# Queries projected one head earlier and rotated inside the softmax, in the first attention of a five-stage tower

## The chip, the cores and the metric

The kernel runs on one core of one Trainium2 chip. The metric is device time in microseconds (us), lower being better. Five engines work side by side, each through its own list of instructions: TensorE (PE for matmuls, PEld for weight loads), VectorE (DVE), ScalarE (ACT), GpSimd (POOL) and SyncE (SP, which issues transfers). They wait for one another through semaphores.

## The reference

Five stages follow one another over 16 images: a token mixer, a first attention, a feed-forward, a second attention and a mixture of experts, with a layer norm after each of the last four. The change is in the first attention alone, which is, for every image `h` of 256 rows and 512 columns (shapes of one image, from the reference with its settings):

```python
q = (h @ w_q).reshape(b, s, 16, 128).transpose(0, 2, 1, 3)
k = (h @ w_k).reshape(b, s, 4, 128).transpose(0, 2, 1, 3)
v = (h @ w_v).reshape(b, s, 4, 128).transpose(0, 2, 1, 3)
q = q * cos + rotate_half(q) * sin
k = k * cos + rotate_half(k) * sin
k, v = repeat(k, 4), repeat(v, 4)
scores = q @ k.T / sqrt(128)            # causal, window 256
probs = softmax(scores + bias)
out = (probs @ v).transpose(0, 2, 1, 3).reshape(b, s, 2048) @ w_o
h = layernorm(h + out)
```

## The kernel before

`attention0_loop` is written by hand, engine by engine. `all_images` runs image 0, a loop over images 1 to 14 and image 15, and for each image 18 steps `s` (16 heads and two more in which the last heads drain). In a step every engine does its part of several heads at once, in a fixed order, and all order between engines is in semaphores.

Every product is taken as three matmuls (`mm3`, L430 to L432) of high and low parts, so each operand needs a high part (a ScalarE copy) and a low part (a subtraction).

Step `s` holds, engine by engine:

- TensorE: the scores `sc` of head s (6 matmuls); the product of probabilities and values `oTp` of head s-2 (6); the query projection `proj` of a coming head (12, `queries`); three transposes of the probabilities of head s-1 (`pTp`, L742 to L744); the output product `acc` of head s-2 (6, `output`). The projections go round three PSUM banks.
- VectorE: the masked scores with their row maxima (L959) of head s; the low part of `oTp` (`oTl`, L966) of head s-2; the reciprocal of the sums (L971) and the scaling of the probabilities (L974, two instructions) of head s; the three rotation products (L891, L892 with the sine, L893 with the cosine, `rope`) of a coming head; the low part of the transposed probabilities (`pTl`, L982) of head s-1.
- ScalarE: the high part of the rotated query (`qh`, L771) of head s+1; `oTh` (L795) of head s-2; the exponentials (L800) of head s; `pTh` (L808) of head s-1.
- GpSimd: the sum of the rotation's products (L833) and then the low part of the rotated query (`ql`, L838), both of head s+2.

The waits that matter below: `oTp` of a head waits for `pTl`; `acc` waits for `oTl`; the scores wait for `ql`; the reciprocal waits for the exponentials; `oTl` waits for `oTh`, which waits for `oTp`. The products of a query's rotation lie in one pair of buffers (`turn`), so the sine products of the next head wait until `ql` of the head before is done (`rope_lo`). Between images, `rest` projects the keys 2 and 3, the query of head 0, the values and the query of head 1; in steps 1 and 2 VectorE does the layer norm of the image before (`variance`, L933 to L942, and `normalise`, L947), and in steps 14 and 15 TensorE transposes the next image's rows.

Of the kernel before, what the change touches and what calls it, by code (L numbers as in the profile page):

```python
# [5 lines left out]
ALU = mybir.AluOpType  # L6
# [533 lines left out]
def attention0_loop(nc, m, wq, wk, wv, wo, rope_in, mask_in, ident_in, h0, h1):  # L540
# [101 lines left out]
    @block.tensor  # L642
    def _(pe):
        pe.sem_inc(sc_ready, 2)
        pe.sem_inc(pt_ready, 2)
        for first in (proj_ready, pv_ready, o_done):
            pe.sem_inc(first, 1)
        pe.wait_ge(consts, 64)

        def bank(im, u):  # L650
            pe.wait_ge(proj_used, im.u + (u + 1))
            return proj[u % 3]

        def x_transpose(im, t):
            pe.wait_ge(x_landed, im.i * (16 * ST) + 16 * (t + 1))
            b = bank(im, t)
            for c in range(CD):
                mm = pe.transpose(b[:, c * P:(c + 1) * P], xs[:, c * P:(c + 1) * P], ident[:, :])
            mm.then_inc(proj_ready, 1)

        def keys(im, g):
            b = bank(im, K_UNIT[g])
            if g == 0:
                pe.wait_ge(proj_used, im.u + (3 + ST))
            for c in range(CD):
                mm = mm3(pe, b[:, 0:S], [x[:, c, g * HD:(g + 1) * HD] for x in wk], [x[:, c, :] for x in xT],
                         c == 0, c == CD - 1)
            mm.then_inc(proj_ready, 1)

        def values(im, t):  # L670
            b = bank(im, V_UNIT[t])
            for c in range(CD):
                mm = mm3(pe, b[:, :], [x[:, c, t * P:(t + 1) * P] for x in xT], [x[:, c, :] for x in wv],
                         c == 0, c == CD - 1)
            mm.then_inc(proj_ready, 1)

        def queries(im, h):
            b = bank(im, Q_UNIT[h])
            for c in range(CD):
                mm = mm3(pe, b[:, 0:S], [x[:, c, h * HD:(h + 1) * HD] for x in wq],  # L680
                         [x[:, c, :] for x in xT], c == 0, c == CD - 1)
            mm.then_inc(proj_ready, 1)

        def output(im, h):
            pe.wait_ge(ot_lo, im.n + (h + 2))
            if h == 0:
                pe.wait_ge(ln_var, im.i + 1)
            for t in range(ST):
                mm = mm3(pe, acc[t][:, :], [x[:, t * P:(t + 1) * P] for x in oT], [x[:, h, :] for x in wo],
                         h == 0, h == NH - 1)  # L690
            mm.then_inc(o_done, 1)

        def start(im):
            x_transpose(im, 0)
            x_transpose(im, 1)
            for g in range(2):
                keys(im, g)
            rest(im)

        def rest(im):  # L700
            keys(im, 2)
            keys(im, 3)
            queries(im, 0)
            values(im, 0)
            values(im, 1)
            queries(im, 1)

        def step(im, s, after, before):
            n = im.n
            if head(s):  # L710
                h, g = s, s // REP
                pe.wait_ge(rope_lo, im.r + (NKV + h + 3))
                pe.wait_ge(mx_ready, n + (h + 1))
                qh = q[h % 2]
                mm3(pe, sc[:, 0:P], [x[:, 0:P] for x in qh], [x[:, g, 0:P] for x in kT], True, True)
                mm3(pe, sc[:, P:3 * P], [x[:, P:S] for x in qh], [x[:, g, :] for x in kT], True, True)\
                    .then_inc(sc_ready, 1)
            if head(s - 2):
                h, g = s - 2, (s - 2) // REP
                pe.wait_ge(pt_lo, n + (h + 2))  # L720
                pe.wait_ge(ot_lo, n + (h + 1))
                if h == 0:
                    pe.wait_ge(proj_used, im.u + (4 + V_UNIT[1]))
                mm3(pe, oTp[:, 0:S], [x[:, 0, g * HD:(g + 1) * HD] for x in v], [x[:, 0:S] for x in pT], True,
                    False)
                mm3(pe, oTp[:, P:S], [x[:, 1, g * HD:(g + 1) * HD] for x in v], [x[:, S:3 * P] for x in pT],
                    False, True).then_inc(pv_ready, 1)
            if head(s + 2):
                queries(im, s + 2)
            elif after and s < NH:  # L730
                x_transpose(after, s - (NH - 2))
            elif after and s == NH:
                keys(after, 0)
                keys(after, 1)
            if s == 1 and before:
                output(before, NH - 1)
            if head(s - 1):
                h = s - 1
                pe.wait_ge(p_ready, n + (h + 1))
                pe.wait_ge(pt_lo, n + (h + 1))  # L740
                pr = prob[h % 2]
                pe.transpose(pTp[:, 0:P], pr[:, 0:P], ident[:, :])  # L742
                pe.transpose(pTp[:, P:2 * P], pr[:, P:2 * P], ident[:, :])
                pe.transpose(pTp[:, 2 * P:3 * P], pr[:, 2 * P:3 * P], ident[:, :]).then_inc(pt_ready, 1)  # L744

            if head(s - 2) and not (after and s == NH + 1):
                output(im, s - 2)
            elif after and s == NH + 1:
                rest(after)

        all_images(pe, start, step)
# [127 lines left out]
    def _(dve):  # L879
# [3 lines left out]
        dve.wait_ge(consts, 64)  # L883

        def rope(im, u, r):

            b, (p, p_turned) = proj[u % 3], products(r)
            dve.wait_ge(proj_ready, im.u + (u + 2))

            dve.wait_ge(rope_lo, im.r + (r + (1 if 0 < r <= PAIRED else 2)))  # L890
            dve.tensor_tensor(p_turned[0:64, :], b[64:P, 0:S], sin[0:64, :], ALU.mult)  # L891
            dve.tensor_tensor(p_turned[64:P, :], b[0:64, 0:S], sin[64:P, :], ALU.mult)  # L892
            dve.tensor_tensor(p, b[:, 0:S], cos[:, :], ALU.mult).then_inc(proj_used, 1)  # L893

        def x_split(im, t):
            dve.wait_ge(split_hi, im.i * (2 * ST) + (t + 1))
# [12 lines left out]
        def queries(im, h):  # L909
            rope(im, Q_UNIT[h], NKV + h)  # L910
# [40 lines left out]
        def step(im, s, after, before):  # L951
            n = im.n
            if head(s):
                h = s
                dve.wait_ge(sc_ready, n + (h + 3))
                dve.wait_ge(pt_ready, n + (h + 1))
                carry_wait(dve, dve_passed)
                for t, (a, b) in enumerate(((0, P), (P, 3 * P))):
                    ins = dve.tensor_tensor_reduce(out=prob[h % 2][:, a:b], in0=sc[:, a:b],  # L959
                                                   in1=mask[:, 2 * P - (b - a):2 * P], scale=-SCALE, scalar=BIG,  # L960
                                                   op0=ALU.add, op1=ALU.min, accum_out=mx[:, h % 2, t:t + 1])
                ins.then_inc(mx_ready, 1)
            if head(s - 2):
                h = s - 2
                dve.wait_ge(ot_hi, n + (h + 1))
                dve.tensor_tensor(oT[1][:, :], oTp[:, 0:S], oT[0][:, :].bitcast(F32), ALU.subtract)\  # L966
                   .then_inc(ot_lo, 1)
            if head(s):
                h = s
                dve.wait_ge(ex_ready, n + (h + 1))  # L970
                dve.reciprocal(inv[:, h % 2, :], sums[:, h % 2, :]).then_inc(inv_ready, 1)  # L971
                dve.wait_ge(inv_ready, n + (h + 1))
                for t, (a, b) in enumerate(((0, P), (P, 3 * P))):
                    ins = dve.tensor_scalar(prob[h % 2][:, a:b], prob[h % 2][:, a:b], inv[:, h % 2, t:t + 1],  # L974
                                            None, ALU.mult)
                ins.then_inc(p_ready, 1)
            if head(s + 2):
                queries(im, s + 2)
            if head(s - 1):
                h = s - 1  # L980
                dve.wait_ge(pt_hi, n + (h + 1))
                dve.tensor_tensor(pT[1][:, :], pTp[:, 0:3 * P], pT[0][:, :].bitcast(F32), ALU.subtract)\  # L982
                   .then_inc(pt_lo, 1)
            if s == 1 and before:
                variance(before)
            if s == 2 and before:
                normalise(before)
            if after and s in (NH - 2, NH - 1):
                x_split(after, s - (NH - 2))
            elif after and s == NH:  # L990
                keys(after, 0)
                keys(after, 1)
            elif after and s == NH + 1:
                rest(after)
# [1472 lines left out]
```

## Time and profile before

| | |
|---|---|
| time, median of 3 runs | 3706.67 us (3703.02 to 3706.78) |
| the profiled execution | 3699.43 us, span 3697.6 us |
| busy share of the span: PE, PEld | 82%, 70% |
| busy share: DVE, ACT, POOL | 68%, 43%, 26% |

The span is what the profiler saw of one execution; the sums below are made against that execution. The first attention begins with its keys near 290 us and ends near 1855 us. Shares are averages over five stages with different limits, so a stage is read from its own rows.

### The profile page before, as it was taken

Reading aid. Unit: us, or ns where it says so; the run is one execution under the profiler, and the core shown is the slowest. Engines: PE = TensorE matmul, PEld = TensorE weight load, DVE = VectorE, ACT = ScalarE, POOL = GpSimd, SP = SyncE. Lnnn points to the kernel's source line nnn. Section 1 sums busy time; section 2 is a strip of 40 time slices with the busy share of each in tenths; the row PEclk is TensorE's granted clock in tenths of the full one; section 3 lists DMA queues with packets and bytes.
Section 4 is the critical chain, followed back from the end, with each engine's and each line's share of the span. In section 5 each row is a group of like instructions: output and inputs, shape, how many; then the busy total and the mean of one; then the engine's idle time right before and its main releaser. Section 6 shows DMA issues by size and latency. Waiting matters only on the chain. (4 is left out here: it accounts for less than half of the span.)

```text
span 3697.6 us, 60641 instructions
## 1 busy us (share of the span) xinstructions
PE 3033.5 (82%) x18926; PEld 2602.2 (70%) x18926; DVE 2507.4 (68%) x6815; ACT 1572.4 (43%) x4548; POOL 957.2 (26%) x1195
## 2 busy tenths in 40 slices
PE   4768999999999999999958888889865798888830
PEld 4667888888888888888837777777753577777720
DVE  9975666666666666666657777777745556666635
ACT  5533333333333333334336555555544234444412
POOL 0002333333333333222212221222110612222235
PEclk9999999999999999999969898999987899999965
DMA  2220000000000000000010000000011014455435
GB/s 84 74 98 20 18 18 17 17 17 17 17 17 9 11 17 17 17 17 17 12 55 13 23 23 12 23 23 23 12 64 68 18 34 155 162 178 176 159 120 186
DMA packets 121354, 190.34 MB, mean 51 GB/s; under 512 B 74865, under 2 KB 77554, under 8 KB 115090
## 3 DMA queue, kind: packets, MB, share of 16 engines
q1 hardware_dynamic: 106642, 147.96, 12.1%
q0 software_dynamic: 14592, 41.04, 4.1%
q8 instruction: 43, 0.70, 0.1%
q14 instruction: 77, 0.63, 0.1%
HBM read 131.22 MB, written 57.75 MB: 51 GB/s over the span
## 5 line engine op out<-in xcount | busy, mean ns | idle before, releaser
L833 POOL TENSOR_TENSOR turn<-turn 128x256 f32<-128x256 f32 x272 | 198.6, 730 | 862.3 <-DVE turn L893 862.3
L771 ACT ACTIVATE qh<-turn 128x256 fp32r<-128x256 f32 x240 | 100.4, 418 | 514.0 <-POOL turn L833 511.6
L430 PE MATMUL proj<-xTh,wqh 128*128 128x256 f32 x1024 | 303.7, 297 | 0.0
L432 PE MATMUL proj<-xTh,wql 128*128 128x256 f32 x1024 | 293.8, 287 | 0.0
L431 PE MATMUL proj<-xTl,wqh 128*128 128x256 f32 x1024 | 293.6, 287 | 0.0
L1402 ACT ACTIVATE b_prob<-b_prob,b_mx 128x128 f32<-128x128 f32 (+1 forms) x512 | 227.0, 447 | 51.7 <-DVE b_mx L1580 51.0
L430 PE MATMUL acc<-woh,oTh 128*128 128x512 f32 x512 | 226.0, 441 | 23.6 <-DVE oTl L966 19.5
L800 ACT ACTIVATE prob<-prob,mx 128x128 f32<-128x128 f32 (+1 forms) x512 | 226.2, 445 | 40.0 <-DVE mx L959 40.0
L838 POOL TENSOR_TENSOR ql<-turn,qh 128x256 fp32r<-128x256 f32 x240 | 176.8, 737 | 133.7 <-ACT qh L771 133.7
L1331 PE MATMUL b_oTp<-b_pTh,b_vh 128*128 128x256 f32 (+1 forms) x512 | 162.6, 318 | 58.0 <-DVE b_pTl L1587 57.3
L420 PE MATMUL kps<-vv,s 128*128 128x64 f32 x512 | 136.2, 422 | 87.5 <-DVE s L296 46.1
L966 DVE TENSOR_TENSOR oTl<-oTp,oTh 128x256 fp32r<-128x256 f32 x256 | 108.4, 423 | 140.7 <-ACT oTh L795 139.0
L432 PE MATMUL acc<-woh,oTl 128*128 128x512 f32 x512 | 203.3, 397 | 0.0
L431 PE MATMUL acc<-wol,oTh 128*128 128x512 f32 x512 | 202.3, 395 | 0.0
L431 PEld LDWEIGHTS proj<-xTl,wqh 128*128 128x128 f32 x1024 | 199.7, 195 | 0.6
L430 PEld LDWEIGHTS proj<-xTh,wqh 128*128 128x128 f32 x1024 | 199.3, 195 | 0.6
L432 PEld LDWEIGHTS proj<-xTh,wql 128*128 128x128 f32 x1024 | 199.3, 195 | 0.0
L959 DVE CUSTOM_DVE_ANT_0 prob<-sc,mask 128x128 f32<-128x128 f32 (+1 forms) x512 | 162.2, 354 | 50.2 <-PE sc L432 48.7
L430 PE MATMUL e_gu<-e_xTh,e_wh 128*128 128x512 f32 x496 | 193.2, 389 | 1.5 <-DVE e_xTl L2191 1.5
L431 PE MATMUL e_gu<-e_xTl,e_wh 128*128 128x512 f32 x496 | 193.0, 389 | 0.0
L432 PE MATMUL e_gu<-e_xTh,e_wl 128*128 128x512 f32 x496 | 193.0, 389 | 0.0
L430 PE MATMUL oTp<-pTh,vh 128*128 128x256 f32 (+1 forms) x512 | 153.5, 300 | 44.2 <-DVE pTl L982 38.1
(375 smaller groups left out, 10046.9 us busy)
## 6 DMA issues: line engine op xcount, KB each, us to landing
e_wraw<-in_wexp SPq DMA_DIRECT2D x24, 1536.0 KB, 6.6
ys<-e_yb SPq DMA_DIRECT2D x23, 1024.0 KB, 5.3
h<-kout SPq DMA_DIRECT2D x16, 512.0 KB, 3.9
xs<-h SPq DMA_DIRECT2D x32, 256.0 KB, 3.2
res<-h SPq DMA_DIRECT2D x32, 256.0 KB, 3.7
h<-res SPq DMA_DIRECT2D x16, 512.0 KB, 2.8
b_x<-h SPq DMA_DIRECT2D x16, 512.0 KB, 4.1
h<-b_y SPq DMA_DIRECT2D x16, 512.0 KB, 3.1
```

What stands on the lines that cost most here:

```text
L420: mm = pe.matmul(kps[chunk % 4][:, h, :], s1[chunk % S_BUFS][:, h], vv[n % 2][:, j * HC + h, :], start=True, stop=one)
L430: pe.matmul(out, lhs[0], rhs[0], start=start, stop=False)
L431: pe.matmul(out, lhs[0], rhs[1], start=False, stop=False)
L432: return pe.matmul(out, lhs[1], rhs[0], start=False, stop=stop)
L771: act.activation(q[h % 2][0][:, :], products(NKV + h)[0], ACT.Copy).then_inc(rope_hi, 1)
L800: ins = act.activation(prob[h % 2][:, a:b], prob[h % 2][:, a:b], ACT.Exp, bias=mx[:, h % 2, t:t + 1], scale=-1.0, accum_out=sums[:, h % 2, ...
L833: pool.tensor_tensor(a, a, b, ALU.add).then_inc(rope_sum, 1)
L838: pool.tensor_tensor(lo, products(r)[0], hi.bitcast(F32), ALU.subtract).then_inc(rope_lo, 1)
L959: ins = dve.tensor_tensor_reduce(out=prob[h % 2][:, a:b], in0=sc[:, a:b], in1=mask[:, 2 * P - (b - a):2 * P], scale=-SCALE, scalar=BIG, op ...
L966: dve.tensor_tensor(oT[1][:, :], oTp[:, 0:S], oT[0][:, :].bitcast(F32), ALU.subtract)\
L1331: mm = pe.matmul(o[:, first:S], v[seg.parity][a][:, t, cols], p[b][:, keys], start=r == 0 and t == 0 and n == 0, stop=r == 3 and t == 1 an ...
L1402: ins = act.activation(prob[s % 4][:, a:b], prob[s % 4][:, a:b], ACT.Exp, bias=mx[:, s % 4, t:t + 1], scale=-1.0, accum_out=sums[:, seg.pa ...
```

## The change

TensorE's query projections move one head earlier: step s projects head s+3 where it projected head s+2, the query of head 2 is projected in `rest` behind that of head 1, and step 13 has no projection any more (14 and 15 had none before). VectorE's rotation of head s+2 stays in step s and moves forward in it: it stood behind the scaling; now the two sine products follow the maxima directly, and the cosine product stands between `oTl` and the reciprocal. `rope` is cut in two functions for this. The number of instructions stays, and so do ScalarE's and GpSimd's lists.

```diff
--- before.py
+++ after.py
@@ -704,6 +704,7 @@
             values(im, 0)
             values(im, 1)
             queries(im, 1)
+            queries(im, 2)
 
         def step(im, s, after, before):
             n = im.n
@@ -725,9 +726,9 @@
                     False)
                 mm3(pe, oTp[:, P:S], [x[:, 1, g * HD:(g + 1) * HD] for x in v], [x[:, S:3 * P] for x in pT],
                     False, True).then_inc(pv_ready, 1)
-            if head(s + 2):
-                queries(im, s + 2)
-            elif after and s < NH:
+            if head(s + 3):
+                queries(im, s + 3)
+            elif after and NH - 2 <= s < NH:
                 x_transpose(after, s - (NH - 2))
             elif after and s == NH:
                 keys(after, 0)
@@ -883,14 +884,19 @@
         dve.wait_ge(consts, 64)
 
         def rope(im, u, r):
-
-            b, (p, p_turned) = proj[u % 3], products(r)
+            rope_turned(im, u, r)
+            rope_straight(im, u, r)
+
+        def rope_turned(im, u, r):
+            b, p_turned = proj[u % 3], products(r)[1]
             dve.wait_ge(proj_ready, im.u + (u + 2))
 
             dve.wait_ge(rope_lo, im.r + (r + (1 if 0 < r <= PAIRED else 2)))
             dve.tensor_tensor(p_turned[0:64, :], b[64:P, 0:S], sin[0:64, :], ALU.mult)
             dve.tensor_tensor(p_turned[64:P, :], b[0:64, 0:S], sin[64:P, :], ALU.mult)
-            dve.tensor_tensor(p, b[:, 0:S], cos[:, :], ALU.mult).then_inc(proj_used, 1)
+
+        def rope_straight(im, u, r):
+            dve.tensor_tensor(products(r)[0], proj[u % 3][:, 0:S], cos[:, :], ALU.mult).then_inc(proj_used, 1)
 
         def x_split(im, t):
             dve.wait_ge(split_hi, im.i * (2 * ST) + (t + 1))
@@ -960,11 +966,15 @@
                                                    in1=mask[:, 2 * P - (b - a):2 * P], scale=-SCALE, scalar=BIG,
                                                    op0=ALU.add, op1=ALU.min, accum_out=mx[:, h % 2, t:t + 1])
                 ins.then_inc(mx_ready, 1)
+            if head(s + 2):
+                rope_turned(im, Q_UNIT[s + 2], NKV + s + 2)
             if head(s - 2):
                 h = s - 2
                 dve.wait_ge(ot_hi, n + (h + 1))
                 dve.tensor_tensor(oT[1][:, :], oTp[:, 0:S], oT[0][:, :].bitcast(F32), ALU.subtract)\
                    .then_inc(ot_lo, 1)
+            if head(s + 2):
+                rope_straight(im, Q_UNIT[s + 2], NKV + s + 2)
             if head(s):
                 h = s
                 dve.wait_ge(ex_ready, n + (h + 1))
@@ -974,8 +984,6 @@
                     ins = dve.tensor_scalar(prob[h % 2][:, a:b], prob[h % 2][:, a:b], inv[:, h % 2, t:t + 1],
                                             None, ALU.mult)
                 ins.then_inc(p_ready, 1)
-            if head(s + 2):
-                queries(im, s + 2)
             if head(s - 1):
                 h = s - 1
                 dve.wait_ge(pt_hi, n + (h + 1))
```

The list of VectorE in a step in the middle of an image, behind the maxima. `turn` holds rotation products, `oTl` and `pTl` the low parts, `prob` the probabilities. Before:

```order
L966 TENSOR_TENSOR oTl<-oTp,oTh 128x256
L971 RECIPROCAL inv<-sums 128x2
L974 TENSOR_SCALAR prob<-prob,inv 128x128
L974 TENSOR_SCALAR prob<-prob,inv 128x256
L891 TENSOR_TENSOR turn<-proj,sin 64x256
L892 TENSOR_TENSOR turn<-proj,sin 64x256
L893 TENSOR_TENSOR turn<-proj,cos 128x256
L982 TENSOR_TENSOR pTl<-pTp,pTh 128x384
```

and now:

```order
L895 TENSOR_TENSOR turn<-proj,sin 64x256
L896 TENSOR_TENSOR turn<-proj,sin 64x256
L974 TENSOR_TENSOR oTl<-oTp,oTh 128x256
L899 TENSOR_TENSOR turn<-proj,cos 128x256
L981 RECIPROCAL inv<-sums 128x2
L984 TENSOR_SCALAR prob<-prob,inv 128x128
L984 TENSOR_SCALAR prob<-prob,inv 128x256
L990 TENSOR_TENSOR pTl<-pTp,pTh 128x384
```

Nothing stands between the scaling and `pTl` now; two products stand ahead of `oTl` and three ahead of the reciprocal.

The list of TensorE where an image's first scores stand (`proj0` holds the query of head 1). Before:

```order
L430 MATMUL proj0<-xTh,wqh 128x256
L431 MATMUL proj0<-xTl,wqh 128x256
L432 MATMUL proj0<-xTh,wql 128x256
L430 MATMUL sc<-kTh,qh0 128x128
L431 MATMUL sc<-kTl,qh0 128x128
L432 MATMUL sc<-kTh,ql0 128x128
L430 MATMUL sc<-kTh,qh0 128x256
L431 MATMUL sc<-kTl,qh0 128x256
L432 MATMUL sc<-kTh,ql0 128x256
L430 MATMUL proj1<-xTh,wqh 128x256
```

and now, where twelve matmuls into `proj1` have come between:

```order
L430 MATMUL proj1<-xTh,wqh 128x256
L431 MATMUL proj1<-xTl,wqh 128x256
L432 MATMUL proj1<-xTh,wql 128x256
L430 MATMUL sc<-kTh,qh0 128x128
L431 MATMUL sc<-kTl,qh0 128x128
L432 MATMUL sc<-kTh,ql0 128x128
L430 MATMUL sc<-kTh,qh0 128x256
L431 MATMUL sc<-kTl,qh0 128x256
L432 MATMUL sc<-kTh,ql0 128x256
L430 MATMUL proj2<-xTh,wqh 128x256
```

The first scores stand behind the projection of head 2 (`proj1`), and that of head 3 (`proj2`) follows them.

The list of TensorE in step 13, around the transposes of head 12. Before:

```order
L430 MATMUL proj2<-xTh,wqh 128x256
L431 MATMUL proj2<-xTl,wqh 128x256
L432 MATMUL proj2<-xTh,wql 128x256
L742 MATMUL pTp<-ident,prob0 128x128
L743 MATMUL pTp<-ident,prob0 128x128
L744 MATMUL pTp<-ident,prob0 128x128
L430 MATMUL acc0<-woh,oTh 128x512
```

and now:

```order
L430 MATMUL oTp<-pTh,vh 128x128
L431 MATMUL oTp<-pTl,vh 128x128
L432 MATMUL oTp<-pTh,vl 128x128
L743 MATMUL pTp<-ident,prob0 128x128
L744 MATMUL pTp<-ident,prob0 128x128
L745 MATMUL pTp<-ident,prob0 128x128
L430 MATMUL acc0<-woh,oTh 128x512
```

The transposes follow the values' product at once, and so does the output product of head 11.

## Rows read from the trace of the kernel before

**Rows 1.** Waits, 692.4 to 1764.6 us, eleven images: us in total, times, longest.

```profile
PEld oTp L430 <- DVE pTl L982: 66.9, 164, 1.8
```

**Rows 2.** Timeline, one middle step: start us, us, engine, line, operation [idle before <-releaser].

```profile
719.87 0.22 PE L430 MATMUL sc<-kTh,qh 128*128 128x128 f32 x1
...
720.76 0.39 PE L430 MATMUL oTp<-pTh,vh 128*128 128x256 f32 x1
...
720.94 0.29 DVE L959 CUSTOM_DVE_ANT_0 prob<-sc,mask 128x128 f32<-128x128 f32 x1 [0.24 <-PE sc L432]
...
721.50 0.34 PE L430 MATMUL proj<-xTh,wqh 128*128 128x256 f32 x1
...
721.66 0.74 POOL L838 TENSOR_TENSOR ql<-turn,qh 128x256 fp32r<-128x256 f32 x1 [0.61 <-ACT qh L771]
...
722.12 0.42 DVE L966 TENSOR_TENSOR oTl<-oTp,oTh 128x256 fp32r<-128x256 f32 x1 [0.53 <-ACT oTh L795]
...
722.99 0.17 DVE L971 RECIPROCAL inv<-sums 128x2 f32<-128x2 f32 x1 [0.45 <-ACT prob L800]
...
723.19 0.55 DVE L974 TENSOR_SCALAR prob<-prob,inv 128x128 f32<-128x128 f32 x2
...
723.24 0.47 PE L430 MATMUL acc<-woh,oTh 128*128 128x512 f32 x1
...
723.52 0.49 ACT L808 ACTIVATE pTh<-pTp 128x384 fp32r<-128x384 f32 x1 [0.57 <-PE pTp L744]
...
723.77 0.43 DVE L891 TENSOR_TENSOR turn<-proj,sin 64x256 f32<-64x256 f32 x1
...
724.70 0.22 PE L430 MATMUL sc<-kTh,qh 128*128 128x128 f32 x1
...
724.98 0.55 DVE L982 TENSOR_TENSOR pTl<-pTp,pTh 128x384 fp32r<-128x384 f32 x1
...
725.14 0.73 POOL L833 TENSOR_TENSOR turn<-turn 128x256 f32<-128x256 f32 x1 [2.75 <-DVE turn L893]
```

**Rows 3.** Timeline, step 15 of an image, where VectorE has no rotation.

```profile
864.96 0.22 PE L430 MATMUL sc<-kTh,qh 128*128 128x128 f32 x1
...
865.64 0.28 PE L430 MATMUL oTp<-pTh,vh 128*128 128x256 f32 x1
...
866.12 0.29 DVE L959 CUSTOM_DVE_ANT_0 prob<-sc,mask 128x128 f32<-128x128 f32 x1 [0.45 <-PE sc L432]
...
866.28 0.30 PE L658 MATMUL proj<-ident,xs 128*128 128x128 f32 x1
```

**Rows 4.** Single lines L974 and L947: count, then duration in ns, least, median, most.

```profile
L974 DVE TENSOR_SCALAR prob<-prob,inv x512: 285/318/354, 308.3 to 1843.1; 128x128 f32<-128x128 f32 x86, 128x256 f32<-128x256 f32 x85
...
L947 DVE TENSOR_SCALAR res<-res,mv x32: 534/544/712, 417.9 to 1855.2; 128x512 f32<-128x512 f32 x32
```

**Rows 5.** Timeline, step 3 of an image: the normalisation beside GpSimd's sum.

```profile
905.18 0.72 POOL L833 TENSOR_TENSOR turn<-turn 128x256 f32<-128x256 f32 x1 [3.18 <-DVE turn L893]
...
905.49 0.70 DVE L947 TENSOR_SCALAR res<-res,mv 128x512 f32<-128x512 f32 x1
```

**Rows 6.** Timeline, an image's steps 1 to 5: what TensorE and VectorE wait for.

```profile
891.26 0.32 PE L430 MATMUL sc<-kTh,qh 128*128 128x128 f32 x1 [1.57 <-POOL ql L838]
...
895.57 0.17 DVE L971 RECIPROCAL inv<-sums 128x2 f32<-128x2 f32 x1 [1.70 <-ACT prob L800]
...
897.56 0.55 DVE L982 TENSOR_TENSOR pTl<-pTp,pTh 128x384 fp32r<-128x384 f32 x1
...
902.44 0.49 PE L430 MATMUL acc<-woh,oTh 128*128 128x512 f32 x1 [1.55 <-DVE oTl L966]
...
905.62 0.39 PE L430 MATMUL oTp<-pTh,vh 128*128 128x256 f32 x1 [0.85 <-DVE pTl L982]
...
914.80 0.22 PE L430 MATMUL sc<-kTh,qh 128*128 128x128 f32 x1
```

**Rows 7.** Windows, 893.0 to 896.4 us: busy of each engine, then granted clock (PEclk).

```profile
893.00:896.40 3.40, 3.40 (x12) 2.78 (x11) 1.64 (x9) 1.29 (x5) 1.47 (x2) 0.51 0.00 0
```

## The prediction

> **What bounds the kernel now.** I read the waits of the first attention first. TensorE waits for `pTl` 164 times in eleven images, some 15 of the 16 heads of each [rows 1]; the timeline of a middle step shows why. All times below are offsets from the first scores' matmul of a step. There the step takes 724.70 - 719.87 = 4.83 us [rows 2], and TensorE works through it but for one hole: the scores take until 0.89 and the values' product until 1.63 [rows 2], against 0.68 and 1.32 where it need not wait [rows 3]. So TensorE alone would need 4.83 - 0.31 = 4.52. The hole is the wait for `pTl`. Its source `pTh` is done at 723.52 + 0.49 = 724.01, but VectorE begins the three rotations at 723.77 and reaches `pTl` only at 724.98 [rows 2]. VectorE itself is idle for 0.24 + 0.53 + 0.45 us of the step, before the maxima, `oTl` and the reciprocal [rows 2]. In a middle step, then, the order on VectorE is the bound, not its amount of work.
>
> **The change in a middle step.** Nothing is added or removed; the three rotations (0.43 each) go from in front of `pTl` into the idle times.
>
> - *Maxima and sine products.* Maxima begin at 1.07 [rows 2] (1.16 where TensorE was not held up [rows 3]); VectorE is free at 722.12 - 0.53 - 719.87 = 1.72 and done with the sine products at 2.58. These need `ql` of the head before, whose chain begins where its cosine product ends, at 3.43 of the step before (below), thus at -1.09: GpSimd's sum takes 0.73, `ql` begins 0.61 behind it and takes 0.74 [rows 2], and with a hop of 0.1 that gives 1.1, ahead of 1.72.
> - *`oTl`.* Before, it waited for `oTh`, ready for it at 722.12, offset 2.25 [rows 2], and 0.3 earlier once TensorE is not held. Now it runs from 2.58 to 3.00. The output product behind it stood at 723.24, offset 3.37 [rows 2], and would stand at 3.37 - 0.31 = 3.06. It just fits; with the later maxima it is 0.03 late. This is what is late next.
> - *Cosine product, reciprocal, scaling, `pTl`.* The cosine product ends at 3.43, past the exponentials (722.99 - 719.87 = 3.12 before, 0.3 earlier now). Reciprocal 0.17 and scaling 0.55 end at 4.18, `pTl` at 4.73. The next step's values' product wants it at 4.52 + 0.68 = 5.20. So 0.47 is spare, if nothing holds the scaling.
> - *GpSimd's sum beside the scaling.* It follows the cosine product, now from about 3.51 to 4.24, exactly over the scaling, which is issued at 3.62; before, it ran beside `pTl` and the maxima [rows 2]. L974 never took over 0.354 [rows 4], so this overlap is not in the trace. The nearest row is L947, also a scaling of VectorE: it takes 0.544, but 0.70 when issued during that sum, and ends 906.19, 0.29 behind the sum's end [rows 4, 5]. So the scaling is held, by between 0 and what is left of the sum, 0.62; I take 0.4, as in rows 5 the data follow the sum's end directly. `pTl` then ends at 5.13, and 0.07 is spare.
>
> In the Trainium skill the page "SBUF — State Buffer", section "Who interferes with whom", says that a VectorE scaling in a two-port mode and a GpSimd instruction hold a shared port pair for a whole instruction, and the other fully blocks. The trace agrees (0.70 in place of 0.544); taken with the whole rest of the sum it gives the first rival's time, where 0.4 gives the forecast.
>
> Both margins are near zero, so I do not take the full 0.31 per step but **0.25**, a step of 4.58. Bounds: 0.31 (neither late) and 0.10 (full hold, below). Heads 5 to 14 make ten such steps: **2.5 us per image**, 1.0 to 3.1. Step 13 loses 1.43 of projection but gains no more than the others, as `acc` there still waits for `oTl` at 3.0.
>
> **The change at an image's start.** The projection of head 2, 1.43 us, now delays the first scores; the cover is TensorE's wait of 1.57 before the scores of head 1 [rows 6], whose `ql` comes from head 1's rotation and does not move. Cost nothing; with the cover gone it would be 1.43 x 16 = 23 us. In steps 0 and 1 VectorE is idle 1.70 for the exponentials [rows 6] and the rotations now run there. Two steps in a row could save 2 x 1.29; but the rotation of head 3 must wait for `ql` of head 2, and both scalings for GpSimd's sums, so I take `pTl` of head 0 (897.56) 1.2 earlier, between 0 and 1.6. Then comes the layer norm, unchanged, and before `acc` of head 0 (902.44) now two sine products, 0.86: 0.4 of the gain is left there. Further on, the holds of 0.85 in step 3 and some 0.2 more in step 4 [rows 6] go, as `pTl` no longer stands behind rotations; but `normalise` (1.1) and three rotations press on `oTl` of head 1, about 0.5 lost. I take **1.0 per image**, from -0.7 (clock) to 2.6 (no hold, no clock loss).
>
> **Sum.** 16 x (2.5 + 1.0) = 56 us. The profiled execution took 3699.43; it becomes 3643. It lies 7.2 below the median of 3706.67 of the runs, against which the change gives 3651; I forecast **3650**. Bounds: 16 x (3.1 + 2.6) = 91, 3615; 16 x (1.0 - 0.7) = 5, 3702. A difference under 0.2%, 7.4 us, is about what a measurement cannot tell from none.
>
> **Rivals.**
>
> 1. *The scaling waits for the whole of GpSimd's sum.* `pTl` ends at 4.73 + 0.62 = 5.35; with the product's 0.06 behind it the step is 5.35 + 0.06 - 0.68 = 4.73, gain 0.10. For: rows 5. Against: there the delay was 0.16 of 0.41 left. 10 x 0.10 + 0.3 at the start = 1.3, x 16 = 21: 3686. Chance 0.11.
> 2. *The wait moves to `oTl`.* Two sine products ahead of it make it the last arrival: if it is 0.3 later than I count (maxima late, `oTh` late), the step is again 4.83. For: 0.06 of margin only. Against: all its parts are rows. Time 3700 to 3710. Chance 0.10.
> 3. *Slower: scaling and `ql` of the coming head collide as well.* The place is the second scaling instruction. `ql` begins 0.61 behind the sum's end [rows 2], at 4.85. If the second instruction is issued later than that (the reciprocal held by the sum too, and the maxima late), it waits for the end of `ql`, 5.58; with 0.35 and 0.55 `pTl` ends near 6.4 and the step is 5.8, about 1.0 longer: 10 x 1.0 x 16 = 160, 3867. For: VectorE's chain has lost all its idle time. Against: the second instruction is due at 4.3, 0.5 ahead of that point. Chance 0.07.
> 4. *The change does not do what it says* is excluded by the lists of instructions: they show the rotations ahead of the scaling.
>
> **Chances.** Forecast 0.72, rivals 0.11, 0.10 and 0.07. Faster by over 0.2%: 0.72 + 0.11 = 0.83, less 0.02 for a first rival that comes out smaller, is 0.81; the same is 0.10 + 0.02 - 0.01 = 0.11, and slower 0.07 + 0.01, the 0.01 being a second rival that overshoots. The range 3615 to 3702 holds the forecast and the first rival and a part of the second, some 8 in 10.
>
> **What would show it.** Right: in the middle of an image `oTp` no longer waits for `pTl`, the step is near 4.58, L891's counterpart starts right behind the maxima, the scaling has executions longer than 0.354, VectorE's wait before `oTl` is gone. Wrong: TensorE waits for `oTl` in every middle step, `pTl` still ends the wait, or the start of an image, from head 1's to head 5's scores (914.80 - 891.26 = 23.5 [rows 6]), is no shorter.

## The result, and the profile after

The changed kernel takes 3656.99 us (median of 4 runs, 3654.05 to 3657.59), the kernel before 3706.68 us: a ratio of 0.9863, 95% interval 0.9848 to 0.9878. That is 50 us of gain where 56 were forecast, well inside the range. The profiled execution took 3656.74 us (span 3654.9). From the first scores of the first attention to the last it takes 1486.0 us there, against 1535.5 before: 49.5 less, so the gain lies in that stage. (The two profiled executions as wholes differ by 42.7 only; the rest of the kernel took 6.8 longer in the later one.)

I read the change from the starts of a head's scores on TensorE. From one image to the next they were 97.47 us apart before; now they are 94.8 apart in some images and 93.7 in the others. The 97.47 divide into three pieces, each with its own answer (means over the loop's images, 1 to 14):

| from the scores of | before | after | gain | forecast |
|---|---|---|---|---|
| head 5 to head 15 | 47.64 | 45.18 | 2.46 | 2.5 |
| head 1 to head 5 | 23.53 | 22.99 | 0.53 | 1.0 |
| head 15 to head 1 of the next image | 26.31 | 26.34 | -0.03 | 0 |

The first piece came as forecast, the third too; the start of an image gave half of its term.

A middle step of the changed kernel, in the timeline (start us, us, engine, line, operation, and in brackets the idle time before it), against [rows 2]:

```profile
815.30 0.22 PE L430 MATMUL sc<-kTh,qh 128*128 128x128 f32 x1
...
816.37 0.29 DVE L965 CUSTOM_DVE_ANT_0 prob<-sc,mask 128x128 f32<-128x128 f32 x1 [0.66 <-PE sc L432]
...
817.05 0.42 DVE L895 TENSOR_TENSOR turn<-proj,sin 64x256 f32<-64x256 f32 x1
...
817.92 0.42 DVE L974 TENSOR_TENSOR oTl<-oTp,oTh 128x256 fp32r<-128x256 f32 x1
...
818.26 0.41 DVE L899 TENSOR_TENSOR turn<-proj,cos 128x256 f32<-128x256 f32 x1
...
818.40 0.50 PE L430 MATMUL acc<-woh,oTh 128*128 128x512 f32 x1
...
818.75 0.74 POOL L834 TENSOR_TENSOR turn<-turn 128x256 f32<-128x256 f32 x1 [2.52 <-DVE turn L899]
818.78 1.06 DVE L984 TENSOR_SCALAR prob<-prob,inv 128x128 f32<-128x128 f32 x2
...
819.76 0.55 DVE L990 TENSOR_TENSOR pTl<-pTp,pTh 128x384 fp32r<-128x384 f32 x1
819.89 0.22 PE L430 MATMUL sc<-kTh,qh 128*128 128x128 f32 x1
...
820.57 0.28 PE L430 MATMUL oTp<-pTh,vh 128*128 128x256 f32 x1
```

The step is 819.89 - 815.30 = 4.59 us, and `oTp` runs without a wait behind the scores. VectorE's holes before `oTl` and before the reciprocal are gone; one of 0.66 is left, before the maxima. Two things stand in these rows for later. The scaling pair takes 1.06 where it took 0.55 [rows 2], beside GpSimd's sum. And `acc` starts at 818.40, 0.06 behind the end of `oTl`: TensorE does not wait for it visibly, but this is now the arrival with the least margin.

The waits of eleven images (682.0 to 1720.8; total us, times, longest), against [rows 1]:

```profile
DVE prob L965 <- PE sc L432: 101.8, 150, 1.2
...
PE acc L430 <- DVE oTl L974: 42.7, 26, 2.6
...
PEld acc L430 <- DVE oTl L974: 26.5, 37, 1.5
...
PEld oTp L430 <- DVE pTl L990: 21.5, 33, 1.3
```

The wait for `pTl` has gone from 164 times to 33, three in each image: one for head 0, and two behind the last scores, where the heads drain. None is left in the middle. Of TensorE's 26 waits for `oTl`, 11 are for head 0 (2.55 each), 4 for head 1 (0.24), and 11 stand in step 13 (1.25): the projection is gone from that step, but, as forecast, `acc` there still waits for `oTl`, and the step stays at 4.59.

At an image's start the timeline shows (image 3, scores of head 0 at 587.28, of head 1 at 589.72), against [rows 6]:

```profile
588.42 0.29 DVE L965 CUSTOM_DVE_ANT_0 prob<-sc,mask 128x128 f32<-128x128 f32 x1 [0.99 <-PE sc L432]
...
589.72 0.32 PE L430 MATMUL sc<-kTh,qh 128*128 128x128 f32 x1 [0.15 <-POOL ql L839]
...
592.58 0.43 DVE L895 TENSOR_TENSOR turn<-proj,sin 64x256 f32<-64x256 f32 x1 [0.48 <-POOL ql L839]
...
594.96 0.54 DVE L990 TENSOR_TENSOR pTl<-pTp,pTh 128x384 fp32r<-128x384 f32 x1
595.42 1.27 DVE L939 TENSOR_TENSOR res<-res,acc 128x512 f32<-128x512 f32 x2
...
596.73 1.29 DVE L942 BATCH_NORM_STATS2 st<-res 128x6 f32<-128x512 f32 x2
...
599.40 0.43 DVE L895 TENSOR_TENSOR turn<-proj,sin 64x256 f32<-64x256 f32 x1
...
600.27 0.42 DVE L974 TENSOR_TENSOR oTl<-oTp,oTh 128x256 fp32r<-128x256 f32 x1
...
600.82 0.49 PE L430 MATMUL acc<-woh,oTh 128*128 128x512 f32 x1 [2.55 <-DVE oTl L974]
```

The old wait for `ql` is covered, 0.15 in place of 1.57. `pTl` of head 0 comes 594.96 - 589.72 = 5.24 behind head 1's scores, where it came 6.30 behind [rows 6]. But `acc` of head 0 starts 11.10 behind them, against 11.18: of 1.06 gained, 0.08 arrives. Behind `pTl` stand the layer norm of the image before (`res`, `st`), the maxima, and then the two sine products, 0.86, that the change put before `oTl`. TensorE waits 2.55 there, and windows show what follows (us, busy of PE, PEld, DVE, ACT and POOL, then the granted clock):

```profile
602.00:605.40 3.40, 3.40 (x17) 3.21 (x16) 3.02 (x10) 0.52 (x2) 0.73 (x1) 0.50 0.11 43
596.00:601.00 5.00, 2.45 (x21) 2.21 (x20) 4.62 (x16) 1.75 (x6) 0.73 (x2) 1.00 0.00 0
```

In the stretch with the wait the clock is 1.00 (2.4 GHz); in the next it is 0.50 (1.2 GHz) for 3.4 us. Such a stretch stands in 11 of the images 1 to 15. The four without one (4, 7, 10 and 13) go from head 1's to head 5's scores in 22.2 us; the others take 23.3. The clock thus costs some 1.08 us in each image where it falls. The kernel before shows such a stretch too [rows 7], but its images take the same 97.47 with one and without: TensorE did not bound them there. (In its image 5 the stretch lay just ahead of `acc` of head 0; the wait there was 0.03 in place of 1.55, and `acc` started at the same 11.18.)

### The profile page after: what moved, and what is told of

Its sections match the earlier page's. It is cut to its first block and busy times, and to the rows that moved or that the text cites. A ratio compares the mean times of both kernels' runs of the same rounds, so it can differ in the third digit from the quotient of the medians.

```text
span 3654.9 us, 60625 instructions
## 1 busy us (share of the span) xinstructions
PE 3000.4 (82%) x18910; PEld 2602.3 (71%) x18926; DVE 2592.2 (71%) x6815; ACT 1574.5 (43%) x4548; POOL 960.2 (26%) x1195
## 5 line engine op out<-in xcount | busy, mean ns | idle before, releaser
L984 DVE TENSOR_SCALAR prob<-prob,inv 128x128 f32<-128x128 f32 (+1 forms) x512 | 253.7, 535 | 9.1
L796 ACT ACTIVATE oTh<-oTp 128x256 fp32r<-128x256 f32 x256 | 98.4, 384 | 366.3 <-PE oTp L432 366.3
L420 PEld LDWEIGHTS kps<-vv,s 128*128 128x128 f32 x512 | 123.9, 332 | 89.8 <-issue 89.8
```

The costliest lines, as they stand in the source:

```text
L420: mm = pe.matmul(kps[chunk % 4][:, h, :], s1[chunk % S_BUFS][:, h], vv[n % 2][:, j * HC + h, :], start=True, stop=one)
L796: act.activation(oT[0][:, :], oTp[:, 0:S], ACT.Copy).then_inc(ot_hi, 1)
```

## The experiments

Every kernel here computes the whole reference. Ratios are to the kernel before, on the same chip.

**Each half of the change alone.** The first keeps TensorE's part and puts VectorE's rotation back behind the scaling:

```diff
-            if head(s + 2):
-                rope_turned(im, Q_UNIT[s + 2], NKV + s + 2)
             if head(s - 2):
...
-            if head(s + 2):
-                rope_straight(im, Q_UNIT[s + 2], NKV + s + 2)
...
                 ins.then_inc(p_ready, 1)
+            if head(s + 2):
+                queries(im, s + 2)
```

> TensorE projects three heads ahead as in the change, VectorE rotates behind the scaling as before. Theory (the gain is VectorE's order; the projection alone only makes it possible): the middle step stays at 4.83 us, TensorE waits for pTl in some 15 heads of an image as before, and the added projection before an image's first scores is covered by the wait before the scores of head 1: 3700 to 3715, no difference from 3706.7. Rival (an earlier projection is itself worth something, as TensorE has it ready sooner): middle steps under 4.75, 3690 or less.

3718.45 us, ratio 1.0024 (1.0014 to 1.0035). The old wait stands as before, 155 times in the same window (682.0 to 1720.8); below it, one step:

```profile
PEld oTp L430 <- DVE pTl L988: 72.9, 155, 1.8
```

```profile
859.84 0.42 DVE L899 TENSOR_TENSOR turn<-proj,cos 128x256 f32<-128x256 f32 x1
860.18 0.55 DVE L988 TENSOR_TENSOR pTl<-pTp,pTh 128x384 fp32r<-128x384 f32 x1
...
860.78 0.19 PEld L430 LDWEIGHTS oTp<-pTh,vh 128*128 128x128 f32 x1 [0.24 <-DVE pTl L988]
```

The steps take 4.83 again: projecting earlier gains nothing by itself. It costs 0.24%, a little more than the 3700 to 3715 expected: from head 1's to head 5's scores 23.98 in place of 23.53. The wait before the scores of head 1 does not cover the added projection whole; the fourth kernel on an image's start, below, shows why.

The second keeps VectorE's new order and lets TensorE project two heads ahead, as before:

```diff
-            queries(im, 2)
...
-            if head(s + 3):
-                queries(im, s + 3)
-            elif after and NH - 2 <= s < NH:
+            if head(s + 2):
+                queries(im, s + 2)
+            elif after and s < NH:
```

> VectorE rotates between maxima and scaling as in the change, TensorE projects two heads ahead as before. Theory: the sine products now wait for a projection of the same step, which ends near 2.9 us of it, so oTl ends near 4.3 and acc follows it: a middle step of 5.8, 1.0 us more than before, for some 10 steps of 16 images: about 3860. Rival (the projection had slack, the order alone gives the gain): 3657.

3893.82 us, ratio 1.0491 (1.0473 to 1.0508); a middle step takes 5.95. The sine products now wait for the projection of their own step, some 1.3 each time, and TensorE for `oTl` (waits from 682.0 to 1720.8):

```profile
DVE turn L894 <- PE proj L432: 158.4, 122, 1.8
PEld acc L430 <- DVE oTl L973: 151.8, 124, 1.4
```

`oTl` stands behind them and `acc` behind it. So the parts are not two gains that add: the gain is the order on VectorE, and the earlier projection is what makes that order possible.

**The scaling held by GpSimd's sum.** With the cosine product behind the scaling, the sum comes later and the hold goes:

```diff
-            if head(s + 2):
-                rope_straight(im, Q_UNIT[s + 2], NKV + s + 2)
             if head(s):
...
                 ins.then_inc(p_ready, 1)
+            if head(s + 2):
+                rope_straight(im, Q_UNIT[s + 2], NKV + s + 2)
```

> As the change, but the cosine product stands behind the scaling, so that GpSimd's sum starts past it. Theory (the scaling is held by GpSimd's sum by about half a us, and that is just covered): the scaling pair falls back from 1.06 to 0.55 us, pTl comes some 0.3 us earlier, and the middle step stays at 4.55 to 4.65 since oTl decides; ql comes some 0.8 later, which may press on the next sine products by a tenth: 3650 to 3675. Rival (the hold is in the path of the step): the step falls to 4.5 or less, 3640 or less. Rival (the scaling is slow for another reason, its place behind the reciprocal): the pair stays near 1.06.

```profile
816.84 0.55 DVE L982 TENSOR_SCALAR prob<-prob,inv 128x128 f32<-128x128 f32 x2
...
817.30 0.42 DVE L899 TENSOR_TENSOR turn<-proj,cos 128x256 f32<-128x256 f32 x1
...
817.63 0.55 DVE L990 TENSOR_TENSOR pTl<-pTp,pTh 128x384 fp32r<-128x384 f32 x1
...
817.80 0.73 POOL L834 TENSOR_TENSOR turn<-turn 128x256 f32<-128x256 f32 x1 [2.54 <-DVE turn L899]
```

In the timeline the pair is back at 0.55, and yet the step stays at 4.59: 3659.95 us, ratio 0.9868 (0.9848 to 0.9888), no different from the change. The hold is real and costs nothing in a middle step.

**What is late next.** If `oTl` has no margin, the cosine product ahead of it too must lengthen the step:

```diff
                 rope_turned(im, Q_UNIT[s + 2], NKV + s + 2)
+            if head(s + 2):
+                rope_straight(im, Q_UNIT[s + 2], NKV + s + 2)
             if head(s - 2):
...
-            if head(s + 2):
-                rope_straight(im, Q_UNIT[s + 2], NKV + s + 2)
```

> As the change, but the cosine product too stands ahead of oTl. Theory (oTl is now the last arrival at the output product, with no margin): every middle step grows by the product's 0.43, to 5.0, over 10 steps of 16 images 69 us, less what the earlier cosine product gives back: 3700 to 3735, above the kernel before. Rival (there is slack before the output product): the step stays at 4.6 and the time at 3657.

3730.24 us, ratio 1.0044 (1.0027 to 1.0061). The step is 4.92, longer by 0.33 of the 0.42 that the product takes, and from 682.0 to 1720.8 the weight load for `acc` waits 132 times where it waited 37:

```profile
PEld acc L430 <- DVE oTl L976: 62.3, 132, 1.8
```

Two sine products fit ahead of `oTl`, a third product does not: enough to lose the whole gain and some more.

**The start of an image.** Four kernels ask what kept half of its term. In the first the layer norm on VectorE is spread over the steps: the residual sum in step 1, the statistics in 2 and 3, the moments in 4, the normalisation in 6 and 7, and `acc` of head 0 waits for the residual sum alone. Its core:

```diff
             if h == 0:
-                pe.wait_ge(ln_var, im.i + 1)
+                pe.wait_ge(acc_free, im.i + 1)
...
-                variance(before)
-            if s == 2 and before:
-                normalise(before)
+                residual(before)
+            if s in (2, 3) and before:
+                stats(before, s - 2)
+            if s == 4 and before:
+                moments(before)
+            if s in (6, 7) and before:
+                normalise(before, s - 6)
```

> The change, with the layer norm of the image before spread over steps 1 to 7 (the sum with the residual in step 1, statistics in 2 and 3, moments in 4, normalisation in 6 and 7), and the output product of head 0 waiting for the sum with the residual alone. Theory (at an image's start the changed kernel is bound by VectorE, whose 3.2 us of layer norm stand between pTl and oTl of head 0, so TensorE waits 2.5 us for oTl): acc of head 0 starts some 2 us earlier, pTl of head 1 too, the granted clock no longer falls, and the image takes about 3 us less, 91.5 us: x 15 = 45 us, 3605 to 3620. Rival (TensorE or the exponentials bound the start): less than 1 us per image, 3645 or more.

3611.9 us, ratio 0.9747 (0.9726 to 0.9767). An image takes 91.24, and no stretch of the loop shows a low clock. The wait that stood at 2.55:

```profile
681.39 0.49 PE L430 MATMUL acc<-woh,oTh 128*128 128x512 f32 x1 [0.44 <-DVE oTl L980]
```

So VectorE's layer norm, in front of `oTl`, bounds the start of an image. Against the images of the change that keep their clock (93.7) it gains 2.5; the rest of the gain is the clock that no longer falls. The layer norm was there before the change as well; I did not spread it in the kernel before, so how much of these 45 us needs the change is open.

The second gives TensorE work in the wait: the projection of head 5 is computed twice in step 2 of each image but the first, the second over the first, with the same values. The last argument keeps the added one from announcing its bank. This is work added:

```diff
+            if s == 2 and before:
+                queries(im, s + 3, False)
             if head(s + 3):
```

> The change, with the projection of head 5 computed twice in step 2 of images 1 to 15 (the second overwrites the first): 12 matmuls, 1.43 us, inside TensorE's wait of 2.54 us for oTl of head 0. Theory (that wait lowers the granted clock of TensorE, and the low stretch behind it costs about 1.1 us in two images of three): the wait shrinks to 1.1, fewer stretches at the low clock, 0 to 11 us less than the change, 3646 to 3657, in spite of more work. Rival (the clock costs nothing there, as VectorE bounds): the same time. Rival (TensorE bounds the start): 1.43 x 15 = 21 us more, 3678.

3650.69 us, ratio 0.9841 (0.9822 to 0.986). Its `acc` of head 0 and the window behind it:

```profile
600.79 0.49 PE L430 MATMUL acc<-woh,oTh 128*128 128x512 f32 x1 [1.11 <-DVE oTl L977]
```

```profile
600.00:605.00 5.00, 4.21 (x30) 3.96 (x31) 4.91 (x15) 2.06 (x8) 1.47 (x2) 1.00 0.01 3
```

`acc` starts at the same point, 11.1 behind head 1's scores, but the clock behind it stays at 1.00, and every loop image takes 93.7. The interval of the time overlaps that of the change, so it was run once more beside the change itself:

> The projection of head 5 twice in step 2, on the same chip as the change itself. Theory of the clock: 0.001 to 0.003 below the change's ratio, and the granted clock in the stretch behind the wait at 1.0 in most images. Rival (the difference was the chip): the same ratio within 0.001.

> The changed kernel itself, for a comparison on the same chip with the next one: 0.986 of the kernel before.

3648.41 us (ratio 0.9843, 0.9828 to 0.9859) against 3657.86 (0.9868, 0.9852 to 0.9884) for the change. By the whole time the intervals still overlap, so the time alone does not settle it; by the profile it is plain: 22.2 us from head 1 to head 5 in all loop images of both executions with the doubled projection, but in four of fifteen, and five of fifteen, in the two executions of the change, with 23.3 in the rest.

The third takes the two sine products out of the way of that wait: in step 2, `oTl` goes ahead of the maxima and the sine products.

```diff
             n = im.n
+            if s == 2 and before:
+                h = s - 2
+                dve.wait_ge(ot_hi, n + (h + 1))
+                dve.tensor_tensor(oT[1][:, :], oTp[:, 0:S], oT[0][:, :].bitcast(F32), ALU.subtract)\
+                   .then_inc(ot_lo, 1)
...
-            if head(s - 2):
+            if head(s - 2) and not (s == 2 and before):
```

> The change, with oTl of head 0 ahead of the maxima and the sine products in step 2 of images 1 to 15. Theory: acc of head 0 starts 1.7 us earlier, but the rest of VectorE's step 2 and the normalisation stay as much work, so pTl of head 1 and oTl of head 1 become the next waits and most is given back: 0.3 to 1.3 us per image, 3637 to 3653. Rival (oTl's place behind the sine products is the whole loss at the start): 1.7 x 15 = 26 and more, 3630 or less.

3644.33 us, ratio 0.9824 (0.9807 to 0.9841); an image takes 93.5, again without a low clock in the loop. Step 2 falls from about 9.0 to 7.0 and step 3 rises to 6.57, since maxima and rotation come later instead: against the images of the change that keep their clock, only 0.2 is left.

The fourth puts the projection of head 2 behind the first scores, in step 0, and not ahead of them in `rest`:

```diff
-            queries(im, 2)
...
+            if s == 0:
+                queries(im, 2)
```

> The change, with the projection of head 2 behind the first scores in step 0, in front of that of head 3. Theory (in the change it delays the first scores by 1.43, which the wait before the scores of head 1 covers for TensorE; but the maxima of head 0 wait about 1.0 us for those scores, and the rotations of heads 2 and 3 follow them): scores of head 1 at the same time, pTl of head 0 some 0.7 us earlier, 0.3 to 0.7 per image: 3645 to 3652. Rival (the cover is whole, VectorE had the time): 3657. Rival (head 2's rotation now waits for its projection): slower, 3665.

3644.8 us, ratio 0.9821 (0.9799 to 0.9842). From head 15 to head 1 it takes 26.3, as the change does and as before, so TensorE did not pay for the projection. From head 1 to head 5 it takes 21.73 or 22.78 (low clock), against 22.2 or 23.3: 0.5 less. Its timeline says why:

```profile
678.19 0.28 DVE L966 CUSTOM_DVE_ANT_0 prob<-sc,mask 128x128 f32<-128x128 f32 x1
...
680.58 0.32 PE L430 MATMUL sc<-kTh,qh 128*128 128x128 f32 x1 [0.16 <-POOL ql L840]
...
685.32 0.56 DVE L991 TENSOR_TENSOR pTl<-pTp,pTh 128x384 fp32r<-128x384 f32 x1 [0.27 <-ACT pTh L810]
```

The maxima of head 0 start 2.39 ahead of head 1's scores and without a wait; in the changed kernel they start 1.30 ahead, behind 0.99 of idle time. `pTl` follows at 4.74 in place of 5.24.

The spread layer norm and the later projection of head 2 together:

> Both: the layer norm spread over steps 1 to 7, and the projection of head 2 behind the first scores. Theory (both shorten VectorE's chain at an image's start, the one behind pTl of head 0 and the other ahead of it): most of both, 0.7 us per image less than the spread alone, ratio 0.970 to 0.975, 3598 to 3612. Rival (once the layer norm is spread, TensorE bounds the start and the second gains nothing): 0.9747 as the spread alone.

3599.61 us, ratio 0.9719 (0.9701 to 0.9736): the fastest kernel here, 105 us below the 3704.57 that the kernel before took beside it. An image takes 90.77, 0.47 less than with the spread alone (0.7 was expected). The later projection gave 0.5 by itself, so the two gains add.

## Why the prediction was right, and where it was not

- **The middle step.** Forecast 4.58, measured 4.59; heads 5 to 15 give 2.46 per image, forecast 2.5. The walk holds at each offset from the scores: maxima 1.07 (forecast 1.07), sine products 1.75 (1.72), `oTl` 2.62 to 3.04 (2.58 to 3.00), `acc` 3.10 (3.06). The 4.58 itself was a value taken between two bounds, a gain of 0.25 between 0.10 and 0.31; that it is met to 0.01 is in part luck. The forecast that step 13 gains no more than the others held too.
- **The hold of the scaling.** Taken at 0.4, it measures 1.06 - 0.55 = 0.51. The first instruction of the pair carries it; the pair ends at 819.84, 0.35 behind the end of the sum. The scaling was issued at 3.48 and not at 3.62, so `pTl` ends at 5.01 all the same, ahead of the forecast's 5.13, and `oTp` wants it at 820.57 - 815.30 = 5.27: 0.26 to spare. Removing the hold leaves the step alone. The Trainium skill, page "SBUF — State Buffer", section "Who interferes with whom", says that a VectorE scaling in a two-port mode and a GpSimd instruction contend for a shared port pair, and that the one issued later fully blocks. The row agrees in that the pair ends only behind GpSimd's sum, and differs in the size: the sum had 819.49 - 818.78 = 0.71 left, and 0.51 was lost, so the measured 0.51 is what counts here.
- **What is late next.** `oTl` was named, with a margin near zero; one more product ahead of it made the step 4.92.
- **Projection of head 2, "cost nothing".** Right for TensorE: the scores of head 0 come later, those of head 1 do not. The cover was not examined for VectorE, which waits 0.99 for the delayed scores: 0.5 us per image.
- **The start of an image, 1.0 forecast, 0.53 measured: the mis-sized term.** The forecast was 0.4 ahead of `acc` of head 0 and 1.1 - 0.5 behind it. Ahead of it, `pTl` of head 0 came 1.06 earlier and not 1.2, and with the layer norm unchanged and two sine products of 0.86 behind it only 0.08 arrived. Behind it, more came than forecast: in image 4, which keeps its clock, steps 3 and 4 take 5.05 and 4.59 in place of 5.64 and 5.22, and the 0.5 to be lost at `oTl` of head 1 is a wait of 0.25. So with the clock up the start gains 23.5 - 22.2 = 1.3, above the forecast. The clock then takes 1.08 back in 11 images of 15, 0.8 on the mean. The prediction foresaw the wait (2.5 forecast, 2.55 measured) and the fall behind it, but kept the fall for the bounds and put it at nothing in the 1.0. The doubled projection shows the clock's part, as it changes neither VectorE's order nor when `acc` starts. That errors of both signs left 0.53, and the total so near, is partly luck.
- **The sum.** 16 x (2.46 + 0.53) = 48, against 49.5 between the first and the last scores and 50 by the medians.
- **The rivals.** The full hold would have made the step 4.73; measured 4.59. A long wait at `oTl` in each step and the second collision with `ql` did not come: the scaling is issued at 3.48, and `ql` of the coming head runs from 820.10 - 815.30 = 4.80, by when the pair has ended (4.54).

Open: why images 4, 7, 10 and 13 keep the clock, though TensorE waits there as long (2.55 us before `acc` of head 0 in image 4).

## What to carry to other kernels

When a stall comes from the order on an engine, count its idle holes in a step and place the moved work there; then name the next arrival and its margin, since one operation too many in a hole (here 0.42 us ahead of `oTl`) loses the whole gain. A projection that fills TensorE's idle time can still cost, if another engine waits for the work it delays. After a long wait, ask for the clock of the next stretch as well as for the wait.

## What the hardware showed unexpectedly

- Extra matmuls shortened the time from one image to the next. With 1.4 us of repeated projection, TensorE's wait fell from 2.55 to 1.11 us, and the granted clock in the next stretch stayed at 2.4 GHz; without it, it was at 1.2 GHz for 3.4 us in 11 of the images 1 to 15.
- The hold by GpSimd falls on the first of two scaling instructions alone. In the group of all executions the least, median and longest durations are 285, 344 and 802 ns, where the longest before was 354 [rows 4]:

```profile
L984 DVE TENSOR_SCALAR prob<-prob,inv x512: 285/344/802, 308.6 to 1794.7; 128x128 f32<-128x128 f32 x86, 128x256 f32<-128x256 f32 x85
```

  By shape (groups of instructions, 682.0 to 1720.8: busy us, then mean ns) the first, 128x128, takes 729 ns on the mean and the second 342; in the kernel before they took 287 and 348:

```profile
L984 DVE TENSOR_SCALAR prob<-prob,inv 128x128 f32<-128x128 f32 x176 | 128.2, 729 | 6.2
...
L984 DVE TENSOR_SCALAR prob<-prob,inv 128x256 f32<-128x256 f32 x176 | 60.2, 342 | 0.0
```
